# An attention and mixture-of-experts layer: the norm stage in a new order

### What is the reference?

```python
latent = layernorm(x) @ Wc_down            # x: (4, 1024, 256), latent: 128 wide
q  = latent @ Wq_up                        # 16 heads of 16
kv = latent @ Wkv_up                       # one key and one value head of 16
att = softmax(mask(q @ k.T / 4)); y = (att @ v) @ Wc_proj
x = x + layernorm(y)
x = x + layernorm(experts(layernorm(x)))   # expert = argmax(layernorm(x) @ centroids.T)
```

### What was edited?

Each engine's loop over the eight tiles becomes a written-out list of calls. "k" is made first of the five pieces, before "q00". VectorE copies the whole of "k" to `R1` as well, and the values of batch 0 are turned from there like those of the later batches, not made by 16 matmuls. The last two `down` and the logits of the last two batches move out of the norm stage: those of tile 6 and batch 2 between the first max events, those of tile 7 and batch 3 behind the first scores. `XT` has five buffers, not three. In block 0 the first "m" event stands four max events behind its last maximum, not five; scores begin after 20 maxima, not 22, and their pace in block 0 has a new middle point. One group of weight loads on SyncE starts a block earlier. In the diff, the loops that the lists replace are cut.

```diff
-FIRST = ("q00", "k", "q01", "q10", "q11")
-FIRST_AT = {2: ("q00",), 3: ("k", "q01"), 4: ("q10", "q11")}
+FIRST = ("k", "q00", "q01", "q10", "q11")
...
 LEAD = 38
-EARLY = 22
+EARLY = 20
+MIDDLE = 45
 MLAT = 5
+FIRST_MLAT = (4, 5)
...
-    c0 = cols[UNIT_AT[C0 + 1]]
+    c0, c1 = cols[UNIT_AT[C0 + 1]], cols[NU]
 
     def reached(x):
-        return EARLY + x * (c0 + LEAD - EARLY) / c0 if x < c0 else x + LEAD
+        if x < c0:
+            return EARLY + x * (MIDDLE - EARLY) / c0
+        return MIDDLE + (x - c0) * (c1 + LEAD - MIDDLE) / (c1 - c0) if x < c1 else x + LEAD
...
         for c in range(QC):
-            marks.append((NM * r + SET_LAST[c] + MLAT + 0.5, ("m", r, c)))
-    marks.append((SET_LAST[0] + 0.3, ("values", 0, None)))
+            marks.append((NM * r + SET_LAST[c] + (MLAT if r else FIRST_MLAT[c]) + 0.5, ("m", r, c)))
+    marks.append((EARLY - 1.8, ("values", 0, None)))
...
-FOLD_AT = 6
+LATE_AT = 4
+PARTS_AT = 7
...
-        XT = [W1s[:, c, e * F:(e + 1) * F].rearrange("p (c t) -> p c t", c=DC) for c, e in ((1, 2), (1, 3), (0, 5))]
+        XT = [W1s[:, c, e * F:(e + 1) * F].rearrange("p (c t) -> p c t", c=DC) for c, e in ((1, 2), (1, 3), (0, 5), (0, 1), (1, 1))]
...
-        ltp = bank[:, 4, :]
-        lxp = [bank[:, 5, :]] * (B - 1) + [bank[:, 3, :]]
+        ltp = [bank[:, 4, :]] * (NT // QT - 2) + [bank[:, 0, :], bank[:, 3, :]]
+        lxp = [bank[:, 5, :]] * (B - 2) + [bank[:, 2, :], bank[:, 3, :]]
...
+
+            part(0)
+            part(1)
+            pool.wait_ge(w_in, 48)
+            pool.tensor_copy(WqT[:, :, :, :], Wq[:, :].rearrange("p (g h d) -> p g d h", g=NG, h=GH))\
+                .then_inc(wq_turned, 1)
+            for k in range(2):
+                pool.memset(K[k][:, :], 1.0).then_inc(ones_set, 1)
+            for k in range(2):
+                pool.memset(V[k][:, :, :, :], 1.0).then_inc(ones_set, 1)
+                pool.memset(MP[k][:, :, :], LOWEST).then_inc(ones_set, 1)
+            part(2)
+            third("k")
+            part(3)
+            third("q00")
+            third("q01")
+            for t in range(4, N1):
+                part(t)
+            third("q10")
+            third("q11")
...
+                if name == "k":
+                    dve.tensor_copy(R1[KEPT:2 * KEPT, :], bank).then_inc(v_copied, 1)
...
+            def norm(t):
                 dve.wait_ge(rstd, t + 1)
                 past(dve, xt_ready, t - 1)
                 for i in range(HT):
                     normalise(dve, t, i).then_inc(xn_dve, 1)
+
+            statistics(0, 0)
+            statistics(1, 1)
+            inverse(0, 0)
+            norm(0)
+            inverse(1, 1)
+            norm(1)
+            statistics(2, 2)
+            inverse(2, 2)
+            norm(2)
+            statistics(3, 0)
+            centre()
+            remainder("k")
+            remainder("q00")
+            inverse(3, 0)
+            norm(3)
+            remainder("q01")
+            statistics(4, 1)
+            inverse(4, 1)
+            norm(4)
+            statistics(5, 2)
+            statistics(6, 0)
+            inverse(5, 2)
+            norm(5)
+            remainder("q10")
+            x_logits(dve, 0)
+            statistics(7, 1)
+            inverse(6, 0)
+            norm(6)
+            remainder("q11")
+            inverse(7, 1)
+            norm(7)
+            x_logits(dve, 1)
...
+            def first(name):
+                i, bank, _ = spot(name)
+                pe.wait_ge(wq_turned, 1)
+                pe.wait_ge(lt_copied, QC)
+                past(pe, first_left, i - 1)
+                if i == FIRST.index("k") + 2:
+                    pe.wait_ge(v_copied, 1)
+                piece(pe, 0, name, bank).then_inc(first_ready, 1)
...
+            turn(0)
+            turn(1)
+            down(pe, 0)
+            down(pe, 1)
+            turn(2)
+            first("k")
+            first("q00")
+            down(pe, 2)
+            turn(3)
+            first("q01")
+            c_turn()
+            down(pe, 3)
+            x_parts(pe, 0)
+            turn(4)
+            first("q10")
+            x_fold(pe, 0)
+            down(pe, 4)
+            turn(5)
+            first("q11")
+            x_parts(pe, 1)
+            down(pe, 5)
+            turn(6)
+            x_fold(pe, 1)
+            turn(7)
...
+            turned(0)
+            turned(1)
+            root(2, 2)
+            latent(0, 0)
+            latent(1, 1)
+            turned(2)
+            root(3, 0)
+            first("k")
+            first("q00")
+            second("k")
+            second("q00")
+            latent(2, 0)
+            turned(3)
+            first("q01")
+            root(4, 1)
+            second("q01")
+            c_copy()
+            latent(3, 1)
+            x_copy(0)
+            turned(4)
+            root(5, 2)
+            root(6, 0)
+            first("q10")
+            latent(4, 0)
+            second("q10")
+            turned(5)
+            root(7, 1)
+            first("q11")
+            x_copy(1)
+            second("q11")
+            latent(5, 1)
+            turned(6)
+            turned(7)
+            latent(6, 0)
+            x_copy(2)
+            return latent, x_copy
...
-                if b:
-                    pe.wait_ge(v_copied, b)
-                    rows = slice(KEPT, 2 * KEPT)
-                    for i in range(BW):
-                        last = pe.transpose(bank[:, i * KEPT:(i + 1) * KEPT], R1[rows, i * P:(i + 1) * P],
-                                            ident[rows, rows])
-                    return last
-                for j in range(TB):
-                    last = pe.matmul(bank[:, j * HD:(j + 1) * HD], LT[:, b * T + j * P:b * T + (j + 1) * P],
-                                     Wkv[:, HD:2 * HD], start=True, stop=True)
+                pe.wait_ge(v_copied, b + 1)
+                rows = slice(KEPT, 2 * KEPT)
+                for i in range(BW):
+                    last = pe.transpose(bank[:, i * KEPT:(i + 1) * KEPT], R1[rows, i * P:(i + 1) * P], ident[rows, rows])
...
             for k in range(EVENT_AT[0]):
                 if k == 2:
-                    down(pe, N1 - 1)
-                    x_parts(pe, B - 1)
-                    pe.wait_ge(lx_done, B - 1)
+                    pe.wait_ge(lx_done, B - 2)
                 if k == 3:
-                    pe.wait_ge(lt_copied, N1)
-                if k == FOLD_AT:
-                    x_fold(pe, B - 1)
+                    pe.wait_ge(lt_copied, N1 - 2)
+                if k == LATE_AT:
+                    down(pe, N1 - 2)
+                if k == PARTS_AT:
+                    pe.wait_ge(xt_copied, N1)
+                    x_parts(pe, B - 2)
+                if k == PARTS_AT + 3:
+                    x_fold(pe, B - 2)
                 event(k)
+            pe.wait_ge(lx_done, B - 1)
+            pe.wait_ge(lt_copied, N1 - 1)
             for n in range(NB):
                 for s in range(len(STEPS)):
                     for u in range(UNIT_AT[s], UNIT_AT[s + 1]):
                         scores(n, s, u)
                         for k in range(EVENT_AT[NU * n + u], EVENT_AT[NU * n + u + 1]):
                             event(k)
+                    if n == 0 and s == 0:
+                        down(pe, N1 - 1)
+                    if n == 0 and s == 1:
+                        pe.wait_ge(lt_copied, N1)
+                        x_parts(pe, B - 1)
+                    if n == 0 and s == 2:
+                        x_fold(pe, B - 1)
...
+                    if n == 0 and s == 0:
+                        latent(N1 - 1, 1)
+                    if n == 0 and s == 1:
+                        x_copy(B - 1)
...
-            events(0, FOLD_AT + 2)
-            x_logits(dve, B - 1)
-            events(FOLD_AT + 2, EVENT_AT[0])
+            events(0, PARTS_AT + 5)
+            x_logits(dve, B - 2)
+            events(PARTS_AT + 5, EVENT_AT[0])
             for n in range(NB):
                 for s in range(len(STEPS)):
-                    events(EVENT_AT[NU * n + UNIT_AT[s]], EVENT_AT[NU * n + UNIT_AT[s + 1]])
+                    lo, hi = EVENT_AT[NU * n + UNIT_AT[s]], EVENT_AT[NU * n + UNIT_AT[s + 1]]
+                    behind = 2 if n == 0 and s == 2 else 0
+                    events(lo, hi - behind)
+                    if behind:
+                        x_logits(dve, B - 1)
+                        events(hi - behind, hi)
...
-                    if s == 4 and n == 2:
+                    if s == 4 and n == 1:
                         sp.wait_ge(lt_copied, N1)
```

More of the change, by code:

```diff
@@ L269, in attention @@
         k_in = sem("k_in")
+        v_copied = sem("v_copied")
         q_in = [sem(f"q_in{g}") for g in range(NG)]
@@ L411, in third, with part @@
                 pool.tensor_tensor(parts(name)[2], rest, parts(name)[1], ALU.subtract).then_inc(first3, 1)
-            for t in range(N1):
+            def part(t):
                 pool.wait_ge(rstd, t + 1)
@@ L472, in remainder @@
```

(46 more changed lines are left out.)

### What does the profiler show before the change?

How to read it: one execution, slowest core, us unless ns; L and a number is a source line. 1 busy time by engine, 2 the same in 40 slices (tenths; PEclk the granted TensorE clock), 3 DMA queues, 4 the chain that set the end, 5 groups by cost and what they waited for, 6 DMA issues and landing times. The chain is left out here.

```text
span 878.6 us, 20231 instructions
## 1 busy us (share of the span) xinstructions
PE 819.5 (93%) x5484; PEld 489.4 (56%) x5485; DVE 640.9 (73%) x2136; ACT 550.7 (63%) x1244; POOL 292.1 (33%) x547
## 2 busy tenths in 40 slices
PE   7998999999999999999999999469999999999993
PEld 3533333333333333333333338359999999999992
DVE  7789989898989898898988606835555555555552
ACT  3624768677767777676776776156666666666661
POOL 4502322433244233432233222042444444444211
PEclk9978999999999999999999999679999999999998
DMA  6111223222311111111143227930000100110000
GB/s 204 42 41 62 79 98 111 67 82 87 104 61 48 38 63 51 57 34 55 56 145 93 83 79 247 335 103 25 30 31 31 35 29 27 36 33 24 19 18 2
DMA packets 55764, 62.92 MB, mean 72 GB/s; under 512 B 13166, under 2 KB 47366, under 8 KB 55568
## 3 DMA queue, kind: packets, MB, share of 16 engines
q1 hardware_dynamic: 51952, 53.71, 18.8%
q0 software_dynamic: 3744, 8.40, 3.0%
HBM read 36.12 MB, written 9.57 MB: 52 GB/s over the span
## 5 line engine op out<-in xcount | busy, mean ns | idle before, releaser
L1075 ACT ACTIVATE W2s<-bank 128x512 f32<-128x512 f32 (+1 forms) x512 | 257.2, 572 | 124.9 <-PE bank L987 122.6
L1131 DVE CUSTOM_DVE_ANT_0 room_kv<-bank,causal 128x384 bf16<-128x384 f32 (+3 forms) x512 | 220.6, 485 | 31.3 <-PE bank L956 30.1
L987 PE MATMUL bank<-W2s,room_kv 99*128 99x512 bf16 (+3 forms) x768 | 225.5, 331 | 5.1 <-ACT W1s L1075 3.3
L956 PE MATMUL bank<-room_kv,W2s 96*128 96x512 bf16 (+3 forms) x768 | 221.8, 334 | 5.7 <-DVE R L1099 3.3
L1134 DVE TENSOR_REDUCE MP<-bank 128x1 f32<-128x512 f32 x256 | 162.9, 680 | 13.6 <-PE bank L956 13.4
L1263 POOL TENSOR_SCALAR_AFFINE_SELECT W2s<-W2s 128x512 f32<-128x512 f32 x96 | 60.9, 635 | 288.1 <-ACT W2s L1075 286.0
L987 PEld LDWEIGHTS bank<-W2s,room_kv 99*128 99x128 bf16 x768 | 67.8, 97 | 146.5 <-ACT W2s L1075 64.5
L1531 PEld LDWEIGHTS hp<-XNT,LT 128*128 128x128 f32 x1248 | 146.7, 193 | 3.7 <-DVE XNT L1608 1.8
L1531 PE MATMUL hp<-XNT,LT 128*128 128x128 f32 x1248 | 147.1, 277 | 1.4 <-DVE XNT L1608 1.4
L1539 PE MATMUL yp<-W2s,LT 128*128 x624 | 141.2, 379 | 0.7 <-DVE z L1620 0.7
L1004 PE MATMUL bank<-W2s,room_kv 128*32 128x512 f32 (+2 forms) x1152 | 128.6, 531 | 0.2 <-ACT W1s L1061 0.2
(11 more groups left out here) (188 smaller groups left out, 769.8 us busy)
## 6 DMA issues: line engine op xcount, KB each, us to landing
W2s<-W2s SPq DMA_DIRECT2D x160, 64.0 KB, 2.6
W1s<-in_L_ffn_W_dram SPq DMA_DIRECT2D x8, 1024.0 KB, 5.3
W2s<-in_L_ffn_W_dram SPq DMA_DIRECT2D x8, 1024.0 KB, 6.8
Y<-in_L_attn_x_dram SPq DMA_DIRECT2D x8, 512.0 KB, 6.2
Y<-W1s SPq DMA_DIRECT2D x32, 128.0 KB
W1s<-den_rows SPq DMA_DIRECT2D x16, 256.0 KB
LT<-in_L_attn_x_dram SPq DMA_DIRECT2D x8, 512.0 KB, 6.5
x_rows<-LT SPq DMA_DIRECT2D x8, 512.0 KB, 4.3
```

The source lines that it names most:

```text
L956: last = pe.matmul(bank[:, at:at + w], Q[0:NR, g, i // BW, h, i % BW * P:(i % BW + 1) * P], K[b % 2][0:NR, k * NQ:k * NQ + w], start=True, ...
L987: last = pe.matmul(dst[:, i, :], K[b % 2][0:KR, j * P:(j + 1) * P], Q[0:KR, g, c, h, off:NQ], start=True, stop=True)
L1075: act.activation(PR[t % RB][:, heads[0]:heads[-1] + 1, off:NQ], unit_of(ST[(NU * n + u) % STB], s), ACT.Exp, scale=SCALE).then_inc(exp_don ...
L1131: op = dve.tensor_tensor_reduce(junk[:, done % 2, at:at + w], src, causal[:, NQ - w:NQ], 1.0, LOWEST, ALU.add, ALU.max, dst)
```

### How long did it take before?

| what | before |
|---|---|
| time, median of three runs | 885.42 us (882.59 to 886.0) |
| the profiled execution: time; span | 880.37 us; 878.6 us |
| TensorE busy (matmul) | 819.5 us, 93% of the span |
| VectorE busy | 640.9 us, 73% |
| ScalarE busy | 550.7 us, 63% |
| GpSimd busy | 292.1 us, 33% |
| mean granted TensorE clock | 0.968 of full |

### What happened to the run time?

Change in run time: -0.41%.

The changed kernel takes 878.86 us (median of 14 runs, 875.31 to 882.23). The ratio is 0.9959, 95% interval 0.9944 to 0.9974: 3.7 us faster, 0.4%. The profiled execution is one of the slower ones, 882.16 us, and that of the kernel before is one of its faster ones, 880.37 us, so their stages say more than their spans.

What follows compares the result with a forecast made beforehand. The prediction took TensorE to bound the kernel from about 120 to 540 us, so a shorter front would pass through nearly whole. It summed 5 + 1.5 + 1 less half a microsecond to 7 us, from 885.4 to about 878.3 us (874.0 to 882.5).

Steps and rivals of the forecast that it cites:

- That TensorE bounds the blocks and a shift of the front passes through them: From about 120 to 540 us TensorE is the limit; a shift of the front should reach the end nearly whole.
- "k" made 9 us earlier: In the front, the first part of "k" was put at about 18 us, 9 us earlier, right behind its two latents.
- the chain of the sends: Before the first max, waiting for the DMAs of batch 0's key and query parts; it and TensorE's work must both shrink.
- The first max 5 us earlier: At the end of VectorE's list, then the limit: the first max at about 41 us, 5 us earlier.
- the way to the other side: Strict lists make engines wait, first max no sooner, moved work stalls first scores: about 890 us; chance of slower 0.07.
- 1.5 us for the gap after two maxima: After two maxima, most of VectorE's 1.80 us wait for the late matmuls goes, counted as 1.5 us.
- 1 us for the earlier turned maxima: Before the first score, the "m" event one max sooner and the sooner values copy give about 1 us.
- Half a microsecond less for the moved work: The moved matmuls fit in TensorE's idle time while VectorE bounds the maxima; half a microsecond is deducted for them.
- Delivery to the end: From the front to the kernel's end, the shift arrives nearly whole: 7 us in the sum.

### Why was the prediction right on the time and wrong on the way to it?

I forecast 878.3 us (874.0 to 882.5) and gave 0.74 to a gain of over half a per cent. The time was 878.86, but that is luck: the forecast started from 885.42 us, the median of three runs, and promised 7.1 us, while 882.56 us was measured beside the changed kernel and the gain is 3.7 us, 0.41% (interval 0.26 to 0.56%). A start that was 2.9 us too high hid a gain that was 3.4 us too large, and the gain that was called likely did not come: 0.41% lies within the half per cent that I gave 0.19. Below, "the lead" is how much sooner than in the kernel before a point of the work is reached; the sums that ScalarE copies out, two in each of the 16 blocks, are such points.

- **Main cause of the outcome.** The gain comes with moving the late matmuls (the last two latents and the logits of the last two batches) out of TensorE's list around the first maxima, into stretches where VectorE bounds the work (it was busy for 10.00 of 10 us from 60 to 70 us in the kernel before). With them put back and all else of the change kept, the kernel took 882.41 us against 882.25 for the kernel before (ratio 1.0001), and the first copied-out sum came at 89.38 us, against 89.65 before and 84.84 with the change. That the move alone, with the old lists, would bring as much is not shown.
- **That TensorE bounds the blocks and a shift of the front passes through them: right.** At a full clock the lead hardly changes from block to block. With the waits of the norm stage taken out, 9.92 us of lead at the first sum were 9.21 at the last, 436 us later.
- **"k" made 9 us earlier: right, and worth nothing by itself.** Its first part came at 18.04 us instead of 26.99. I took the chain of the sends as one of two limits, because a DMA released the first max of the kernel before. But TensorE stood idle for only 0.51 us there; its list of work ended at nearly the same moment. In the changed kernel no DMA releases the first max; with the late matmuls put back, "k" came at 18.04 us all the same, and nothing was gained.
- **The first max 5 us earlier: the step that failed.** It came 1.4 us earlier (44.94 instead of 46.35 us on VectorE) in one profile of the changed kernel and 2.6 in a second. I took VectorE's list as the limit and put its end at 41 us, as though it never waited. In the fixed lists VectorE waited 3.54 us at one remainder, for a copy that waited for a matmul that waited for tile 3, which VectorE itself had put behind two other remainders; TensorE was busy for 6.58 of 10 us there instead of 10.00. Of the 3.54 us, 1.25 go with a lower clock of TensorE: the second profile kept the full clock there and waited 2.29. Besides, VectorE took 3.00 us to normalise tile 3, beside GpSimd's subtractions, instead of 1.22. I named waits between the engines as the way to the other side, as an all-or-nothing case; it happened in part. With tile 3 moved ahead of those remainders and a few calls to match, nothing else, the first max came at 39.32 us and the kernel took 875.12 us, 8 us under the kernel before.
- **1.5 us for the gap after two maxima: about right.** The wait of 1.80 us and a small logit step left the first ten maxima, which took 6.6 instead of 8.7 us.
- **1 us for the earlier turned maxima: right on the spot, nothing by the first sum.** From the first max to the first exponential, the changed kernel took 12.43 us with the new event order (first turned maxima one max sooner, scores after 20 maxima) and 13.24 with the old one. But with the old order the first sum stood at 84.81 us, with the new one at 84.84, and 879.55 us were measured against 878.86 and 879.54 in two sets of runs. On the kernel before, whose values are 16 matmuls, the new order cost 3.4 us.
- **Half a microsecond less for the moved work: not shown.** From the first exponential to the first sum, where the second half of the moved work runs, the lead went from 4.5 to 4.8 us in one profile and from 5.7 to 4.8 in the other, whose clock fell to 0.66 from 72 to 76 us.
- **Delivery to the end: the part I did not price.** The front gave 4.8 us at the first sum instead of 7, of which the median keeps 3.7. In the first profile 0.5 us went between the first two sums, as in every kernel with the new event order, 1.6 us where TensorE's clock fell to half at 108 us, 0.2 between the eighth and the ninth sum, 2.7 where the clock fell near 512 us, and 1.5 at the start of the expert stage, where it rose from half later than before. In a second profile of the same kernel the fall at 108 us was absent and its 1.6 us were kept, while the other losses came again. The first profile's span came out 1.8 us longer than that of the one profile of the kernel before, so the gain is read from the medians and not from the spans. The Trainium skill (TensorE: Matmul & The Clock Gate, What's actually happening) says that the engine runs at half rate or full, by how busy it has been. The profiles agree on the two levels, and both falls of the first profile follow a thin stretch (2.89 and 2.85 of 4 us busy). But the same kernel with 2.89 of 4 us at the same place, in the second profile, kept the full clock, so the thin stretch does not settle it.

### What carries over to other kernels?

When a stage's total work looks like the limit, write down each engine's list with its waits before counting on it: a list that puts an engine's own prerequisite behind something that depends on it can lose as much as the reordering gains, and moving a few calls can return it (here 5 us at the first copied-out sum, 3.7 us of the time). Work that is not needed for the next stage belongs in a stretch where another engine is the limit. And a front that is some microseconds shorter does not end the same amount sooner when TensorE's clock falls later in one execution and not in another: compare such changes by a milestone right behind the stage, and by many runs.

### What was not expected of the hardware?

- One instruction stream got its low-clock stretches in different places. The changed kernel's two profiles granted 0.63 and 1.00 from 108 to 112 us, after 2.89 of 4 us busy in both; from 20 to 30 us they granted 0.83 and 1.00, though TensorE was busy for 1.55 us of the first 4 in both, and the second one's first max came 1.2 us sooner.
- Normalising three quarters of a tile took VectorE 1.22 us, but 3.00 us while GpSimd subtracted thirds. The Trainium skill (SBUF — State Buffer, SBUF: two separate sides) says that these two engines share a pair of ports, which for some instructions one of them locks for its whole length. The 3.00 us fit that: GpSimd's two subtractions ran for 1.6 us of them. Beside GpSimd's normalising of the fourth quarter, which took 1.41 us, VectorE kept its 1.22 us, so that operation did not block it.
